# Causal scores from two row halves with keys stored once, two bank pairs in turn, and one bank each for the weighted sums and the output product

## The edit

Keys of a head are stored once (128 partitions hold two heads or two sequences, 64 rows each), so the zeroing of the key blocks falls away and one copy replaces two. A score block is made by two mask products and two products over 64 rows, each pair member in a bank of its own; consecutive blocks use two bank pairs in turn in place of three half banks. The weighted sums lie in `psC` and are copied by one ScalarE instruction; the output product lies in `psA`, with one semaphore wait inside it. The orders on TensorE, VectorE and ScalarE change, and the projection runs one step later.

```diff
-        psB = pb("psB", [P, 512])
-        psT = pb("psT", [P, 2, 512])
+        psBT = pb("psBT", [P, 3, 512])
+        psB = psBT[:, 0, :]
+        psT = psBT[:, 1:3, :]
-        k_bd = sb("k_bd", [P, U, 3, 2 * P])
+        k_all = sb("k_all", [P, U, 3, P])
-        pS = [psB[:, 0:2 * P], psS[:, 0, 0:2 * P], psS[:, 1, 0:2 * P]]
+        pS = [psS[:, :, 0:P], psBT[:, 0:2, 0:P]]
-        pY0 = psT[:, 0, 0:2 * P]
-        pY1 = psA[:, 0:P]
-        pR = psAC[:, :, P:P + C]
+        pR = psA[:, 0:2 * C].rearrange("p (a n) -> p a n", a=2)
+        pY = psC[:, 0:3 * P]
...
-                pool.memset(k_bd[:], 0.0).then_inc(q_kz, 1)
...
-                for e in range(2):
-                    r = slice(HD * e, HD * (e + 1))
-                    act.activation(k[r, 0:2, P * e:P * (e + 1)], k01[r, :, :], ACT.Copy, scale=f).then_inc(q_qe, 1)
+                act.activation(k_all[:, u, 0:2, :], k01, ACT.Copy, scale=f).then_inc(q_qe, 1)
...
# ScalarE, p_ytcopy
-                act.activation(p_yt[b][:, 0, :], pY0, ACT.Copy).then_inc(q_yt, 1)
+                act.activation(p_yt[b][:].rearrange("p c n -> p (c n)")[:, 0:3 * P], pY, ACT.Copy).then_inc(q_yt, 1)
             def stages3(s, b, on):
+                if on(3):
+                    p_ytcopy(s - 3, 1 - b)
                 if on(0):
                     p_exp(s, b, 0)
...
-                if on(2):
-                    p_ytcopy(s - 2, b)
...
# VectorE, last stage
                 if on(2):
                     p_ptcopy(s - 2, b)
-                if s == 1:
-                    gate_weights()
-                if on(1):
-                    p_weigh(s - 1, 1 - b)
-                if on(3):
-                    p_residual(s - 3, 1 - b)
                 if on(0):
                     p_max(s, b, 1)
                 if s == 0:
                     gate_probs()
+                    gate_keep()
                 if on(0):
                     p_max(s, b, 2)
-                if s == 0:
-                    gate_keep()
-                if on(2):
-                    p_ytcopy(s - 2, b)
+                if on(3):
+                    p_residual(s - 3, 1 - b)
                 if on(-1):
                     p_max(s + 1, 1 - b, 0)
+                if s == 0:
+                    gate_weights()
+                if on(0):
+                    p_weigh(s, b)
...
# TensorE
             def p_scores(u, g):
-                wait(pe, q_ex, 3 * (u - 1) + g + 1)
-                pe.matmul(pS[g], ident_b[:], causal[:].rearrange("p a n -> p (a n)"), start=True, stop=True, skip_group_check=True)
+                n = 3 * u + g
+                wait(pe, q_ex, n - 1)
                 q = q_all[:, u, g * P:(g + 1) * P] if g < 2 else q2_all[:, u, :]
-                pe.matmul(pS[g], q, k_bd[:, u, g, :], start=False, stop=True, skip_group_check=True).then_inc(q_sc, 1)
+                for i in range(2):
+                    pe.matmul(pS[n % 2][:, i, :], ident_b[:], causal[:, i, :], start=True, stop=False, skip_group_check=True)
+                for i in range(2):
+                    r = slice(HD * i, HD * (i + 1))
+                    m = pe.matmul(pS[n % 2][:, i, :], q[r, :], k_all[r, u, g, :], start=False, stop=True, skip_group_check=True)
+                m.then_inc(q_sc, 1)
...
# p_pv
-                wait(pe, q_yd, u)
-                wait(pe, q_o, u)
...
# p_project
                 for a in range(2):
+                    r = slice(HD * a, HD * (a + 1))
                     pe.matmul(pR[:, a, :], p_yt[b][:, 0, a * P:(a + 1) * P], wp_f[:, 0, :], start=True, stop=False, skip_group_check=True)
-                for a in range(2):
-                    r = slice(HD * a, HD * (a + 1))
+                    if a == 1:
+                        pe.wait_ge(q_ph, u + 1)
                     m = pe.matmul(pR[:, a, :], p_yt[b][r, 1, 0:P], wp_f[r, 1, :], start=False, stop=True, skip_group_check=True)
+                    if a == 0:
+                        m.then_inc(q_ph, 1)
...
             def stages3(s, b, on):
-                if on(0):
-                    p_scores(s, 1)
+                if on(3):
+                    p_project(s - 3, 1 - b)
+                if on(0):
                     p_scores(s, 2)
                 if on(2):
                     p_pv(s - 2, b)
                 if on(-1):
                     p_scores(s + 1, 0)
                 if on(1):
                     p_pT(s - 1, 1 - b)
-                if on(2):
-                    p_project(s - 2, b)
+                if on(-1):
+                    p_scores(s + 1, 1)
```

More of the change, by code:

```diff
@@ L306, in block_kernel @@
         q_ga = sem("gate_exps")
-        q_kz = sem("p_key_blocks_zeroed")
         q_sc = sem("p_scores")
@@ L317, in block_kernel @@
         q_yt = sem("p_y_copied_act")
-        q_yd = sem("p_y_copied_dve")
+        q_ph = sem("p_first_projected")
         q_pr = sem("p_proj")
@@ L326, in block_kernel @@
         pV = [psC, psD]
-        pS = [psB[:, 0:2 * P], psS[:, 0, 0:2 * P], psS[:, 1, 0:2 * P]]
+        pS = [psS[:, :, 0:P], psBT[:, 0:2, 0:P]]
         pP = [psT[:, 1, :], psD]
-        pY0 = psT[:, 0, 0:2 * P]
-        pY1 = psA[:, 0:P]
-        pR = psAC[:, :, P:P + C]
+        pR = psA[:, 0:2 * C].rearrange("p (a n) -> p a n", a=2)
+        pY = psC[:, 0:3 * P]
+        pY0 = pY[:, 0:2 * P]
+        pY1 = pY[:, 2 * P:3 * P]
         block = ctx.enter_context(nc.Block())
@@ L516, in first_ahead @@
                 gather(4)
-            def clear_keys():
-                pool.wait_ge(s_ul, 2 * T)
-                pool.memset(k_bd[:], 0.0).then_inc(q_kz, 1)
-                pool.wait_ge(q_kz, 1)
             def squares(t, b):
@@ L571, in draining @@
                     rows_ahead(s - 1, 1 - b)
-                if s == T + 3:
-                    clear_keys()
                 if on(3):
@@ L821, in p_qkcopy @@
                 q = q_all[:, at, :].rearrange("p o n -> p (o n)")
-                k = k_bd[:, at, :, :].rearrange("p o x n -> p (o x) n")
                 k01 = pQ[b][:, 0, 2 * P:4 * P].rearrange("p (a n) -> p a n", a=2)
                 f = float(HD) ** -0.5
-                if isinstance(u, int) and u == 0:
-                    act.wait_ge(q_kz, 1)
+                if u == 0:
                     act.wait_ge(s_cvc, 1)
                 act.activation(q, pQ[b][:, 0, 0:2 * P], ACT.Identity, bias=conv_c[:, 3:4], scale=conv_c[:, 1:2]).then_inc(q_qe, 1)
-                for e in range(2):
-                    r = slice(HD * e, HD * (e + 1))
-                    act.activation(k[r, 0:2, P * e:P * (e + 1)], k01[r, :, :], ACT.Copy, scale=f).then_inc(q_qe, 1)
+                act.activation(k_all[:, u, 0:2, :], k01, ACT.Copy, scale=f).then_inc(q_qe, 1)
             def p_thirdcopy(u, b):
@@ L839, in p_thirdcopy @@
                     act.activation(q2_all[r, u, :], pQ[b][0:HD, 1, P * a:P * (a + 1)], ACT.Copy).then_inc(q_q2, 1)
-                    act.activation(k_bd[r, u, 2, P * a:P * (a + 1)], k2[:, P * a:P * (a + 1)], ACT.Copy, scale=f).then_inc(q_q2, 1)
+                    act.activation(k_all[r, u, 2, :], k2[:, P * a:P * (a + 1)], ACT.Copy, scale=f).then_inc(q_q2, 1)
             def p_relu(u, b):
@@ L873, in p_exp @@
                     k = E * a + e
-                    m = act.activation(p_ex[b][:, k, :], pS[g][:, i * P:(i + 1) * P], ACT.Exp, bias=p_nm[b][:, g, i:i + 1],
+                    m = act.activation(p_ex[b][:, k, :], pS[(3 * u + g) % 2][:, i, :], ACT.Exp, bias=p_nm[b][:, g, i:i + 1],
                                        accum_out=p_sum[b][:, k:k + 1])
@@ L1253, in p_conv @@
                 c = q_all[0:HD, bass.ds(u, 1), :].rearrange("p o (a n) -> p (o a) n", a=2)
-                wait(dve, q_qe, 3 * u + 3)
+                wait(dve, q_qe, 2 * u + 2)
                 dve.scalar_tensor_tensor(c[:, :, 1:P], q0[:, :, 0:P - 1], conv_c[0:HD, 0:1], c[:, :, 1:P], ALU.mult, ALU.add).then_inc(q_cv, 1)
@@ L1338, in p_max @@
                 wait(dve, q_ex, 3 * (u - 1))
-                dve.tensor_reduce(p_nm[b][:, g, :], pS[g].rearrange("p (a n) -> p a n", n=P), AX.X, ALU.max, negate=True).then_inc(q_nm, 1)
+                dve.tensor_reduce(p_nm[b][:, g, :], pS[(3 * u + g) % 2], AX.X, ALU.max, negate=True).then_inc(q_nm, 1)
             def p_ptcopy(u, b):
@@ L1354, in p_weigh @@
                 dve.tensor_tensor(p_fc[b][:], p_ri[b][:], g_w[:, 2 * E * u:2 * E * (u + 1)], ALU.mult).then_inc(q_fc, 1)
[L1356 to L1359, removed]
             def p_residual(u, b):
@@ L1652, in p_qk @@
                 wait(pe, q_lo, u + 1)
-                wait(pe, q_qe, 3 * (u - 1))
+                wait(pe, q_qe, 2 * (u - 1))
                 wait(pe, q_q2, 4 * (u - 1))
@@ L1708, in p_project @@
                 wait(pe, q_yt, u + 1)
-                wait(pe, q_yd, u + 1)
                 wait(pe, q_o, u)
                 for a in range(2):
+                    r = slice(HD * a, HD * (a + 1))
                     pe.matmul(pR[:, a, :], p_yt[b][:, 0, a * P:(a + 1) * P], wp_f[:, 0, :], start=True, stop=False, skip_group_check=True)
```

(11 more changed lines are left out.)

## The program it belongs to

```python
qk = x @ Wqk + bqk                       # x: layer norm of h, (16, 128, 192)
for e in range(3):                       # HD = 64
    qe, ke = q[:, :, e], k[:, :, e]      # e == 0: qe goes through a 3-tap convolution
    ve = x @ Wv[e] + bv[e]
    att = jnp.einsum('btd,bsd->bts', qe, ke) * scale
    att = _masked_softmax(att, mask[None])        # causal
    ys.append(jnp.einsum('bts,bsd->btd', att, ve))
combined = (ys * w_e[..., None]).reshape(Bx, Tx, Cx)   # w_e: gate weights, top 2 of 3
return combined @ Wp + bp
```

## Where the time went without the edit

| what | before |
|---|---|
| median of 3 runs | 256.33 us (255.98 to 256.38) |
| the profiled execution's own time | 255.95 us |
| its span in the trace | 253.2 us |
| TensorE busy over the span | 216.7 us, 86% |
| VectorE, ScalarE, GpSimd busy | 193.0, 152.4, 142.6 us |
| 219.90 to 237.80 us: TensorE busy | 17.90 of 17.90 us |
| the same stretch: VectorE, ScalarE, GpSimd busy | 13.26, 10.79, 5.89 us |

### Its profile

One profiled execution on the slowest core, in us unless ns is written; L12 is line 12 of the kernel. 1 busy time (PEld: TensorE's weight loads), 2 busy tenths in 40 slices (PEclk: granted clock), 3 DMA queues, 4 the chain that ended last, 5 costly groups with the idle time before them and its releaser, 6 DMA issues.

```text
span 253.2 us, 6431 instructions
## 1 busy us (share of the span) xinstructions
PE 216.7 (86%) x2140; PEld 149.1 (59%) x2140; DVE 193.0 (76%) x634; ACT 152.4 (60%) x421; POOL 142.6 (56%) x204
## 2 busy tenths in 40 slices
PE   5952577799999999999999678796999987999983
PEld 4721234355666666666666445445999973677762
DVE  7645798889999999999996854229689668677751
ACT  0211235469988888898888786301777766656420
POOL 6477998868897888867543327015446441332420
PEclk9987556579999999999999999999999999999999
DMA  5553110111122122211000000010000000011011
GB/s 82 174 124 66 32 34 17 18 29 35 34 49 44 26 46 47 49 35 30 22 12 8 18 16 19 18 31 0 0 3 1 3 0 0 4 62 34 32 62 62
DMA packets 11435, 8.72 MB, mean 34 GB/s; under 512 B 3143, under 2 KB 10987, under 8 KB 11404
## 3 DMA queue, kind: packets, MB, share of 16 engines
q0 software_dynamic: 3024, 3.25, 7.0%
q1 hardware_dynamic: 7388, 4.58, 6.5%
q10 hardware_dynamic: 992, 0.51, 1.2%
HBM read 4.98 MB, written 1.77 MB: 27 GB/s over the span
## 4 chain that ended last, share of the span: by engine, by line
POOL 40%; PE 27%; issue 14%; DVE 10%; ACT 4%; DMA 4%; POOLq 0%; DVEq 0%; ACTq 0%
POOL word L446 8%; POOL rs L492 7%; POOL word L436 5%; POOL qks L531 4%; POOL sq L526 4%; POOL qks L532 3%; POOL ve L490 2%; PE psAC L1712 2%; PE psT L1645 2%; PE psS L1510 2%; PE psS L1645 2%; PE psS L1682 2%; PE psAC L1715 2%; PE psT L1701 2%; PE psB L1445 2%
## 5 line engine op out<-in xcount | busy, mean ns | idle before, releaser
L1082 DVE TENSOR_REDUCE nmx<-psS 128x4 f16<-128x512 f32 x48 | 33.0, 687 | 4.5 <-PE psS L1456 4.3
L701 ACT ACTIVATE et<-psT 128x512 f32<-128x512 f32 x48 | 28.8, 600 | 6.9 <-PE psT L1474 6.3
L691 ACT ACTIVATE qkt<-psB 128x512 f16<-128x512 f16 x48 | 28.8, 599 | 4.1 <-PE psB L1445 3.7
L531 POOL TENSOR_TENSOR qks<-unit,qks 128x192 f16<-128x192 f32 x16 | 12.7, 793 | 26.5 <-ACT qks L686 26.5
L446 POOL DMA_INDIRECT word<-pos_type_d,ids_c x15 | 24.6, 1642 | 2.9 <-issue 2.9
L1430 PE MATMUL psAC<-wi_f,xt 128*128 128x288 f32 x64 | 24.3, 512 | 1.4 <-ACT xt L653 1.4
L623 POOL TENSOR_TENSOR et<-et,p_fc 128x768 f32<-128x768 f32 x8 | 11.8, 1472 | 23.9 <-DVE p_fc L1354 23.9
L1445 PE MATMUL psB<-ident_h,qks 128*128 128x128 f16 x192 | 19.7, 227 | 3.6 <-POOL qks L532 2.8
L492 POOL TENSOR_TENSOR rs<-ve,minus_half 128x1 f32<-128x1 f32 x32 | 18.4, 576 | 2.5
L436 POOL DMA_INDIRECT word<-in_word_emb,ids_w x16 | 16.7, 1045 | 4.0 <-issue 3.2
L1487 PE MATMUL psD<-et,vaug 128*32 128x128 f32 x384 | 18.2, 290 | 0.6 <-ACT et L701 0.3
(11 more groups left out here) (222 smaller groups left out, 631.3 us busy)
## 6 DMA issues: line engine op xcount, KB each, us to landing
hb<-h1t SPq DMA_DIRECT2D x16, 96.0 KB
out<-sq SPq DMA_DIRECT2D x8, 192.0 KB, 2.0
wi_f<-in_w_in SPq DMA_DIRECT2D x1, 288.0 KB
word<-in_word_emb,ids_w POOLq DMA_INDIRECT x16, 3.5
word<-pos_type_d,ids_c POOLq DMA_INDIRECT x15, 3.5
pos_type_d<-pos_type ACTq DMA_DIRECT2D x1, 192.0 KB, 3.7
w_f<-in_w_qk SPq DMA_DIRECT2D x1, 192.0 KB
wi_r<-in_w_in SPq DMA_DIRECT2D x2, 70.9 KB
```

The source lines that it names most:

```text
L531: pool.tensor_tensor(qks[b][:, 0:H, D:2 * D], u[:, 0:H, :], qks[b][:, 0:H, 0:D], ALU.subtract).then_inc(s_ul, 1)
L691: act.activation(qkt[b][:, g, :, :].rearrange("p a n -> p (a n)"), trb, ACT.Copy).then_inc(s_qkt, 1)
L701: act.activation(et[b][:, 2 * g:2 * g + 2, :, :].rearrange("q j p c -> q p j c"), psT[:, :, 0:2 * P].rearrange("q p (j c) -> q p j c", j=2 ...
L1082: dve.tensor_reduce(dst, psS[:, :, 0:2 * P].rearrange("q p (j c) -> q p j c", j=2), AX.X, ALU.max, negate=True).then_inc(s_mx, 1)
```

## A guess before measuring

TensorE's own list was taken to set the last stage's pace, 4.48 us between projections. The terms -0.3 (key copy), +0.5 (steady stretch), +0.5 (filling) and -1.0 (draining) summed to -0.3 us, giving 256.0 us, range 254.0 to 257.9 us.

## Measured

Slower: a run takes 3.4% more time than it did.

The changed kernel took 266.55 us (median of 4 runs, 264.09 to 274.95) against 256.36 us for the kernel before (4 runs, 255.98 to 258.6): ratio 1.0345, 95% interval 1.0261 to 1.0429. Two more runs of the changed kernel took 265.58 and 273.03 us; the ratio leaves out the slow runs of 273.03 and 274.95 us, in which the clock was lowest (0.870 and 0.881). It is slower; 256.0 us had been forecast, with a range up to 257.9 us.

The account below looks back on a forecast made before the run.

Parts of the forecast that it names:

- the steady stretch: Second term: about five pairs of the last stage on TensorE, net 0.1 us more a pair, +0.5 us in all.
- scores by halves: Last-stage score blocks: overlap against added turns and a second mask load, 0.03 us gained per block, 0.1 us per pair.
- The turn: TensorE's change from 128 rows to 64 in a projection: seems to cost 0.1 us.
- The wait between the halves: In the projection: the new order and its wait keep the overlapping halves apart, estimated 0.2 us more per projection.
- The forecast's way to slower: Last stage: each half product waits out its turn without overlap, 0.4 us more a pair, 257.5 us; slower given 0.38.
- halves fully side by side: Last-stage case: a pair would gain 0.3 us and the time be near 254 us; faster given 0.40.
- The copy of the keys: First term: one of the last pair's two key copies, on the chain into the last stage, falls away: -0.3 us.
- The filling: Third term, start of the last stage: bank pairs wait for earlier exponentials and the projection comes a step later, +0.5 us.
- Draining: Fourth term, end of last stage: weighted sums no longer wait for the residual, saving 1.5 us less some 0.5, so -1.0 us.

## Afterwards

### Why the prediction was wrong

The main cause is TensorE's turns between products over 128 rows and products over 64 rows. They make a pair of sequences 1.02 us longer at full clock (5.50 us against 4.48 us), in a stage where TensorE's list sets the pace. The change added turns in two places: the projection now alternates full and half products, and the scores are made by halves. The shares add up; the last column is the time in the trace from the last gate logits, where the last stage begins, to the last residual:

| kernel | us per pair, clock 1.00 | ratio to before | last stage, us (of it at half clock) |
|---|---|---|---|
| before | 4.48 | 1 | 41.32 (0) |
| before, projection alternating 128 and 64 rows | 5.19 | 1.0275 | 46.97 (0) |
| changed | 5.50 | 1.0345 | 61.46 (34) |
| the same, TensorE kept busy while the stage fills | 5.50 | 1.0333 | 48.48 (0) |
| changed, scores over 128 rows as before | 5.19 | 1.0236 | 47.44 (3.4) |
| changed, projection with zero-padded 128 rows | 4.82 | 1.0353 | 49.04 (17) |
| the same, TensorE kept busy while the stage fills | 4.81 | 1.0001 | 43.26 (0) |
| changed, both over 128 rows | 4.49 | 0.9985 | 42.31 (3.4) |

**The step that failed** is the sum for the steady stretch: 0.2 us more per projection, 0.1 us less per pair for the scores, net 0.1 us a pair. The projection's order measured +0.68 to +0.71 us (5.50 - 4.82, 5.19 - 4.49; in the kernel before, 5.19 - 4.48), and the scores by halves +0.31 to +0.33 us instead of -0.1. Over the first four intervals between projections that was +4.1 us in the trace with the clock kept at 1.00 (22.02 against 17.92 us), where +0.5 us had been forecast for five pairs. The mechanism had been named, and its size was wrong in two ways. The turn was read as 0.1 us, from 0.75 us between two product groups against 0.65 us of passes; with two passes between two turns the step is 0.52 us where 0.33 us are passes, so 0.19 us. And the prediction gave 0.2 us for the whole projection, turns and lost overlap together. Before, the two halves stood together and ran side by side, their passes starting 0.007 us apart, and this overlap paid for their two turns: 1.28 us against 1.30 us for four products of 128 rows. The alternating order has two turns more (2 x 0.19 us) and loses the overlap (two passes, 0.33 us), by this estimate 0.71 us. The wait between the halves, which the prediction also blamed, costs nothing that shows: the alternating order without it has the same steps of 0.52 us. The forecast's way to slower, 0.4 us a pair and 257.5 us, was the right way at two fifths of its size.

The trace shows where a turn's time goes. In the changed kernel the weights of a half product begin to load only as the product itself starts (both at 251.36 us, the weight loads idle for 0.23 us before); in the same order with 128 rows throughout they load 0.16 us ahead (238.46 us for a product at 238.62 us). The Trainium skill, in "TensorEngine Tiling (Array Packing)", Key Properties, says that a change of the tiling mode, as opposed to the tile, drains TensorE. The trace fits this, with 0.19 us for each step here; the drain itself no row shows.

**Scores by halves** were to gain from overlap. The overlap came: the two halves of every block start 0.006 to 0.007 us apart. The gain did not, as the turns cost more: a block takes 0.62 to 0.64 us from its mask to the next work on TensorE, where the three took 0.55, 0.64 and 0.55 us before. So the forecast's case that halves fully side by side would gain 0.3 us a pair fails too. The work behind the blocks is longer as well, since it now follows 64-row products: transposes 0.72 us against 0.66, and the alternating projection 2.08 us against 1.98 behind scores over 128 rows.

**The clock** was not in the prediction at all. It mattered all the same. In the trace of the changed kernel TensorE had little to do while the stage filled (0.09 us busy in the microsecond from 210 us), its clock went from 1.00 to 0.50, and came back 34 us later, although the records show it busy throughout from 220 us. The kernel before had a microsecond as empty (0.09 us busy from 208 us) and kept its clock, so one such gap does not decide it. With the zero-padded projection alone the clock stayed at half for 17 us, and the kernel gained nothing; with 36 idle products in the gaps, products whose results nothing uses, the clock stayed up in the trace, and the ratio fell from 1.0353 to 1.0001. Of the 9.0 us between these two traces 5.8 us lie in the last stage; the rest was lost before it. With score products over 128 rows the clock fell as well, but came back after 3.4 us in both traces. The Trainium skill, in "TensorE: Matmul & The Clock Gate", Part 1, has the clock follow recent activity, with half and full as its levels. The traces agree on the levels, and the falls in the last stage came while it filled with gaps; a list recorded as busy, 5.00 us of 5.00, did not bring the clock back for 25 us here, and there the measurement decides.

Still, the clock is not the main cause of the changed kernel's loss: with the gaps filled and the clock at 1.00 through the last stage the profiled execution took 261.84 us, a span 6.9 us longer than before (the stage begins 0.3 us earlier, then +1.7 us filling, +4.8 us between first and last projection, +0.7 us behind the last). The ratio 1.0345 stands for about 8.8 us; what lies beyond those 6.9 us is left open. The clock is the likeliest, but the changed kernel has no trace of a run in the usual range of 264 to 267 us, and filling the gaps moved its median ratio only to 1.0333.

**The other terms.** The copy of the keys had the right sign and was somewhat larger: from the last pair's query copy to the next copy 0.73 us against 1.26 us, so -0.5 us (-0.3 forecast). The filling, forecast at +0.5 us, was a second miss: from the last gate logits to the first projection the changed kernel with its gaps filled took 12.70 us at full clock against 11.04 us before, so +1.7 us, and without turns 13.20 us, 3.4 us of it at half clock. Without turns the first projection still came only 0.56 us later than before, but that closeness is luck, as the stage had begun 1.6 us earlier in that trace. Draining, forecast at -1.0 us, held without turns: first to last projection took 27.50 us against 28.79 us, all of it gained in the last intervals. It gave less than the two waits of 0.75 us because the projection of the sixth pair now waits for a ScalarE copy that stands behind the last exponentials. In the changed kernel itself the turns took this back: at full clock the last three intervals took 11.57 us against 10.87 us.

### What to carry to other kernels

Half-height products standing together just earned back their turns here (1.28 us for the projection before, 1.30 us for four full products). Alternating them with full products cost 0.19 us a step, and zero-padding them to full height was cheaper (1.30 us against 1.98 us for the same projection behind full scores). Where TensorE's list sets the pace, count the changes of shape in the list, not only the columns. When a stage fills with gaps on TensorE, look at the granted clock behind them before judging a rearrangement: the zero-padded projection was worth nothing where the clock fell (ratios 1.0345 and 1.0353), and 3.3% with the gaps filled (1.0333 and 1.0001; 48.48 and 43.26 us for the last stage in the traces). And compare a stage from its own beginning, as it began up to 3.2 us apart in these traces.

### What the runs showed of the hardware

- A turn between 128 and 64 rows costs about 0.19 us per step at full clock; at half clock the same four steps of a projection took 0.94 us each (two passes of 192 columns about 0.64 us).
- At a turn the next product's weights load only as it starts (both at 251.36 us), between products over 128 rows 0.16 us ahead of it.
- Two products on different halves of the rows ran side by side, starting 0.006 to 0.007 us apart.
- After the clock fell, the changed kernel with score products over 64 rows stood 34 us at half, and 17 us with its projection zero-padded; the two kernels with score products over 128 rows stood 3.4 us. These are four traces, one of each kernel; whether the halves keep the clock down was not isolated.
